# A gated delta-rule block with its MLP: the inversion of the 32x32 triangles issued on GpSimd instead of VectorE

### What does this kernel compute?

```python
# x: (1, 2048, 128) in float32; 8 heads, keys of 128, values of 32
q, k = l2norm(silu(conv4(x @ Wq))), l2norm(silu(conv4(x @ Wk)))
v = silu(conv4(x @ Wv))
alpha, beta = exp(-exp(A_log) * softplus(x @ Wa + dt_bias)), 2 * sigmoid(x @ Wb)
def step(state, inp):                      # once for each of 2048 positions, per head
    q_t, k_t, v_t, a_t, b_t = inp
    retained = einsum('bhvk,bhk->bhv', state, k_t)
    state = a_t * (state - b_t * retained k_t) + b_t * v_t k_t
    return state, einsum('bhvk,bhk->bhv', state, q_t)
out = rms_norm(out) * o_norm_w * silu(x @ Wg)
x = layernorm(x + out @ Wo)
x = layernorm(x + mlp(x))                  # three dense layers with weights of +1 and -1
```

### Which lines change?

The function `invert` moves from the VectorE block into the GpSimd block, with the same operations, shapes, waits and semaphore, and the GpSimd program takes the entries "invert" at the nominal times that VectorE used. The transfers around it and all other work stay as they are.

```diff
@@ GpSimd block @@
+            def invert(s, i):
+
+                base = INV * s
+                if i == 1:
+                    pool.wait_ge(unit_in, 16 * (s + 1))
+                    nc.gpsimd.memset(unit[:, :, :].rearrange("p i t -> p (i t)")[:, 0:B * B:B + 1], 1.0).then_inc(inv_step, 1)
+                n = B - 1 - i
+                cut = prod[:, 0:i * n].rearrange("p (r t) -> p r t", t=n)
+                pool.wait_ge(inv_step, base + 2 * i - 1)
+                nc.gpsimd.tensor_tensor(cut, over(unit[:, 0:i, i], n), unit[:, i, i + 1:B].unsqueeze(1).to_broadcast([P, i, n]),
+                                  ALU.mult).then_inc(inv_step, 1)
+                pool.wait_ge(inv_step, base + 2 * i)
+                nc.gpsimd.tensor_tensor(unit[:, 0:i, i + 1:B], unit[:, 0:i, i + 1:B], cut, ALU.add).then_inc(inv_step, 1)
+
...
+                elif name == "invert":
+                    invert(s, i)
                 elif name == "read":
                     stateg(CPG * s + i)
@@ VectorE block @@
-            def invert(s, i):
...
-            do = {"decay": decay, "scores": scores, "invert": invert, "turn": turn, "keys": keys,
+            do = {"decay": decay, "scores": scores, "turn": turn, "keys": keys,
```

### Where does the old version spend its time?

One profiled execution on the slowest core, in us unless ns is written; L12 is line 12 of the kernel. 1 busy time (PEld: TensorE's weight loads), 2 busy tenths in 40 slices (PEclk: granted clock), 3 DMA queues, 4 the chain that ended last, 5 costly groups with the idle time before them and its releaser, 6 DMA issues.

```text
span 682.1 us, 20387 instructions
## 1 busy us (share of the span) xinstructions
PE 574.0 (84%) x8774; PEld 491.9 (72%) x8774; DVE 349.9 (51%) x885; ACT 302.7 (44%) x531; POOL 151.7 (22%) x169
## 2 busy tenths in 40 slices
PE   4699989817999998899899989998897488898863
PEld 4588867716878887778788877787776477777753
DVE  0787223680243659643536596435457944435432
ACT  3343274112246653654666536546533325435332
POOL 1076723301421321113213211132121001001000
PEclk8599989977979999799999997999986655767665
DMA  5800001111000010210000102100001020000000
GB/s 177 250 28 2 2 8 22 36 35 30 2 14 10 14 45 10 46 27 2 18 11 17 42 9 46 27 3 17 10 16 42 9 56 17 10 2 10 9 9 5
DMA packets 49034, 19.50 MB, mean 29 GB/s; under 512 B 38064, under 2 KB 45488, under 8 KB 48944
## 3 DMA queue, kind: packets, MB, share of 16 engines
q1 hardware_dynamic: 48944, 18.20, 11.1%
HBM read 12.94 MB, written 5.24 MB: 27 GB/s over the span
## 4 chain that ended last, share of the span: by engine, by line
PE 66%; DVE 15%; issue 8%; ACT 4%; DMA 3%; SPq 2%; POOL 2%; DVEq 0%; POOLq 0%; ACTq 0%
PE bank L1170 21%; PE bank L1353 6%; PE recur_ps L1301 4%; PE bank L1198 4%; DVE prod L962 4%; DVE unit L965 3%; PE bank L1233 3%; PE recur_ps L1289 3%; PE bank L1260 3%; PE bank L1224 2%; PE recur_ps L1270 2%; PE recur_ps L1311 2%; PE recur_ps L1278 2%; PE bank L1234 2%; PE bank L1328 2%
## 5 line engine op out<-in xcount | busy, mean ns | idle before, releaser
L1170 PE MATMUL bank<-x,w_taps 128*128 128x256 f16 x1728 | 216.0, 279 | 6.4 <-DVE w_taps L877 5.9
L1170 PEld LDWEIGHTS bank<-x,w_taps 128*128 128x128 f16 x1728 | 164.3, 99 | 37.6 <-issue 9.9
L593 POOL TENSOR_TENSOR sq<-kq 128x512 f32<-128x512 f32 x64 | 67.6, 1057 | 304.5 <-ACT kq L692 298.4
L692 ACT ACTIVATE kq<-bank 128x512 f32<-128x512 f32 x64 | 38.2, 597 | 76.9 <-PE bank L1170 76.6
L1301 PEld LDWEIGHTS recur_ps<-sol,keyd 64*128 64x128 f32 x512 | 40.0, 234 | 10.1 <-issue 6.0
L984 DVE TENSOR_TENSOR keyd<-bank,dend 128x512 f32<-128x512 f32 x32 | 22.0, 690 | 48.2 <-PE bank L1260 48.2
L965 DVE TENSOR_TENSOR unit<-unit,prod 128x30 f32<-128x30 f32 (+14 forms) x120 | 44.4, 370 | 4.1
L1301 PE MATMUL recur_ps<-sol,keyd 64*128 64x32 f32 x512 | 43.7, 318 | 3.1 <-ACT sol L746 3.1
L1353 PE MATMUL bank<-h,w 128*128 128x128 f16 x512 | 44.1, 265 | 2.3 <-DVE h L1085 2.2
L962 DVE TENSOR_TENSOR prod<-unit 128x30 f32<-128x30 f32 (+14 forms) x120 | 43.3, 361 | 2.3
L1353 PEld LDWEIGHTS bank<-h,w 128*128 128x128 f16 x512 | 41.2, 123 | 3.4 <-issue 2.5
(11 more groups left out here) (148 smaller groups left out, 938.8 us busy)
## 6 DMA issues: line engine op xcount, KB each, us to landing
kq<-in_L_attn_conv_k SPq DMA_DIRECT2D x8, 256.0 KB, 9.8
kq<-in_L_attn_conv_q SPq DMA_DIRECT2D x8, 256.0 KB, 9.8
scratch<-nmat SPq DMA_DIRECT2D x64, 32.0 KB, 1.8
unit<-scratch SPq DMA_DIRECT2D x4, 512.0 KB, 3.3
scratch<-unit SPq DMA_DIRECT2D x16, 128.0 KB, 2.2
umat<-scratch SPq DMA_DIRECT2D x64, 32.0 KB, 2.0
nmat<-in_L_attn_x SPq DMA_DIRECT2D x4, 256.0 KB, 3.7
xres<-in_L_attn_x SPq DMA_DIRECT2D x16, 64.0 KB, 2.0
```

Source lines behind the costliest of these rows:

```text
L593: nc.gpsimd.tensor_tensor(sq[:, pos % 2, :].rearrange("p (n t) -> p n t", t=2 * C), src, src, ALU.mult).then_inc(sq_done, 1)
L692: nc.scalar.activation(batch_of(b, HEADS[pos]), ps, ACT.Silu, scale=1 / W_SCALE).then_inc(silu_done, 1)
L1170: last = mm(proj_bank[proj_use[b, pos] % 2][:, slot * BT:(slot + 1) * BT], w_taps[:, 2 * pos + slot, w_part, j, :], x16[:, x_part, b * BT ...
```

### How fast was the old version?

| what | before |
|---|---|
| median of three runs | 687.54 us (685.99 to 689.54) |
| the profiled execution | 683.81 us, span 682.1 us |
| PE busy | 574.0 us (84%) |
| DVE busy | 349.9 us (51%), of it 43.3 us in L962 and 44.4 us in L965 |
| POOL busy | 151.7 us (22%) |
| chain that ended last | PE 66%, DVE 15%, issue 8%, ACT 4%, DMA 3%, SPq 2%, POOL 2% |
| in that chain, L962 and L965 | 4% and 3% of the span |
| PE's wait at L1243 (first product of `cross1`) for the DVE transpose behind the inversion, 117 to 157 us | 16.6 us, once |
| PE's wait at L1320 for DVE's `o_t` (L1051) | 3.9 us in 246 to 290 us, 6.9 us in 513 to 556 us |

### What did the forecast say?

TensorE was taken to set the pace over most of the span (66% of the chain), with the first inversion exposed once in full. The terms 14 + 6 + 0, about 20 us lost, gave 707 us, range 692 to 730 us.

### What happened to the run time?

The kernel now needs 3.4% more time.

The kernel after took 709.76 us (median of 4 runs, 709.54 to 712.94), the kernel before, in runs beside it, 687.25 us (685.99 to 689.54). The ratio is 1.0344 with a 95% interval of 1.0308 to 1.038, so the change costs some 22 us. The traced executions are 707.8 and 682.1 us long; 25.7 us lie between them, some 3 us more than between the medians, because the traced execution of the kernel before was over 3 us faster than its median.

What follows compares the result with a forecast made beforehand.

Steps and rivals of the forecast that it cites:

- the exposed first inversion: First inversion: TensorE waits 16.6 us at its first cross product while VectorE runs 60 dependent operations, about 25 us.
- the work late in GpSimd's queue: Inversions 2 and 3: GpSimd goes from 6.5 to about 41 us of work in 39, so squares and decayed states come late.
- An operation at 0.48 us, 0.1 us for the wait between two: 35 us for an inversion: Inversion on GpSimd: mean 165 elements, 0.58 us per operation with the estimated wait, 35 us for 60, against 25 on VectorE.
- Four squares, 4 us, at the first inversion, and all of it reaches TensorE: 14 us: First inversion: slower operations plus four squares in the same queue, about 4 us, end it some 14 us later for TensorE.
- Two stretches with 3 us lost in each: Inversions 2 and 3, among chunks: late squares and decayed states lose 3 us in each.
- what GpSimd shares with VectorE: Something shared by both engines: beside a square, an addition of 108 elements took 1.08 us instead of about 0.27.
- The relief of VectorE: Inversions 2 and 3: VectorE gets back some 22 of 32 us busy time, returning at most TensorE's 4.7 us idle.
- The fourth stretch about even: Fourth stretch, TensorE busy 29.4 of 43 us: gain and loss about cancel, 0 us.
- The two sides that the prediction let cancel: Fourth stretch: a quicker VectorE against a slower GpSimd queue, together about 0 us.
- The way to the other side: Free waits on GpSimd, first inversion loses 8 us; VectorE returns 4, 4 and 6 us: 681 us; faster by over 0.5%: 0.08.

### Why was the prediction right, and where its terms were off?

The prediction was some 20 us lost, 707 us; it was 709.76 us, some 22 us lost. Its two reasons, the exposed first inversion and the work late in GpSimd's queue, hold with other weights. The sum is closer than its terms, which is in part luck: the three later inversions alone on GpSimd cost 11.6 us between medians, where the prediction had 6 us, and the parts measured one by one add up to 25.3 us, more than the whole.

**The main cause.** GpSimd takes longer for a chain of dependent operations that TensorE waits for once in full, and everything else that GpSimd has to deliver stands in the queue behind it: TensorE's waits for squares went from 2.1 to 45.4 us. With the first inversion alone on GpSimd the kernel took 701.43 us against 687.7 us, with the other three alone there 699.33 us. With all four on GpSimd, but the squares of the keys and queries computed by VectorE, it took 687.18 us (ratio 0.9988, 0.9956 to 1.0019), and the same move of the squares with the inversions on VectorE 690.4 us. With the first inversion on VectorE and the other three on GpSimd, the same move took the kernel from 699.33 to 679.84 us. So at inversions 2 and 3 it is mainly not the slowness of the operations that costs time, but the squares that wait behind them.

**An operation at 0.48 us, 0.1 us for the wait between two: 35 us for an inversion.** The size is right. In the first inversion of the kernel after, 125.6 to 163.1 us, GpSimd is busy 30.0 us with 61 instructions, some 0.5 us each, and the gaps between a step's end and the next start are 0.07 us (160.37 + 0.42 to 160.86 us in the chain of waits). With 3.1 us for three squares inside it the inversion takes 37.4 us instead of 25.0; without them it would be 34.3 us. The slope was assumed too low, 1.65 ns an element from squares and decayed states: the additions go from 250 ns for 30 elements to 689 ns for 240, so 2.1 ns each, and the products from 258 to 665 ns, 1.9 ns each. At the mean of 165 elements that hardly shows. VectorE's operations, where no GpSimd square ran beside them, took 0.21 and 0.41 us for 30 and 240 elements, 1.0 ns each. The Trainium skill, "GPSIMD Engine Reference", section 3.1, has about 2.6 cycles an element for an operation with two inputs on GpSimd against about 1 on VectorE; at its 1.2 and 0.96 GHz that is an estimate of 2.2 and 1.0 ns, and this trace agrees nearly, with 1.9 to 2.1 and 1.0 ns.

**Four squares, 4 us, at the first inversion, and all of it reaches TensorE: 14 us.** The 14 us were 10 us of slower steps and 4 us of squares. The mechanism is right; the size is right between medians of whole kernels (13.7 us with only this inversion on GpSimd, 701.43 against 687.7 us) and too small in the trace, where the stretch from the start of the first inversion to VectorE's first state update is 17.1 us longer. Of the 17.1 us, 9.3 are slower steps (34.3 against 25.0 us), 3.1 the three squares inside, and 4.7 come behind the inversion (27.1 us from its end to the first state update instead of 22.4). Of the last term the sum had only the fourth square, 1.0 us. The other 3.7 us were missing in it: the fourth square comes behind the last step, and TensorE's and VectorE's work in order behind it (norms, keys, reads) can no longer be done while the inversion runs. TensorE executes the first 84 instructions of this work there in 7.5 us (164.16 to 171.69 us, granted clock 0.56), where before it executed the same 84 in 4.5 us (134.87 to 139.36 us, granted clock 1.00) while the inversion ran. From these rows some 3 of the 3.7 us are the lower clock; that is an estimate, as no run changed the clock alone. With the squares on VectorE 11.6 us remain of the 17.1, 11.1 of them the inversion itself.

**Two stretches with 3 us lost in each.** Between the same two state updates around each of them, inversions 2 and 3 lost 4.9 and 4.2 us. The prediction named squares and decayed states that come late, and what GpSimd shares with VectorE; the runs single out the squares. TensorE waited 6.5 and 9.7 us for them in the two stretches, and once VectorE computes them, with the decayed states still in GpSimd's queue, the stretches take 58.3 and 58.1 us in one trace (58.2 and 64.4 in another), against 68.5 and 68.1 us with them on GpSimd and 63.6 and 63.9 us before the change. The relief of VectorE, put at no more than 4.7 us a stretch, shows only then: 5.3 and 5.8 us in the one trace, 5.4 us and none in the other. With the squares in GpSimd's queue the wait for them was larger.

**The fourth stretch about even.** The stretch around inversion 4 took 55.7 instead of 59.3 us, but most of this gain is not shown to come from the change: with the first inversion alone on GpSimd, and this one on VectorE as before, the stretch took 56.6 us. The granted clock goes with it, 0.59 in the trace before, 0.66 after and 0.65 in that kernel. There are no projections left, so no squares. The two sides that the prediction let cancel are both there: TensorE's waits for `o_t` went from 6.9 to 4.6 us and those for ScalarE's `sol` from 2.3 to 0.4 us, and a wait of 4.8 us for the transpose of the slower inverse is new. In every kernel with this inversion on GpSimd that wait lasts 3.7 to 5.5 us, so the slow operations are exposed here too. The rest of the kernel behind it took 2.8 us more than before, 113.0 us at a granted clock of 0.58 against 110.2 us at 0.61; but with only the squares moved and all inversions on VectorE it took 112.2 us at 0.58 as well, so most of this is not due to the change.

**What stays open.** The three later inversions alone on GpSimd cost 11.6 us between medians (8.7 to 13.9 as single times), and their trace shows 6.0 + 4.1 - 2.9 us in stretches 2 to 4; 2.8 us of the rest are a later start of inversion 1, ahead of the change. Why the start differs between executions wasn't tried. Nor is it known why, with all inversions on GpSimd and the squares on VectorE, the third stretch took 58.1 us in one trace and 64.4 us in the other; a wait of 2.2 us for the slow inverse is part of it.

The way to the other side, 681 us with no wait between operations and a VectorE that gives back 4 to 6 us in each later inversion, had the relief of the second and third inversion about right (5.3 and 5.8 us) and the rest wrong: the wait between operations was 0.07 us, the fourth inversion gave no 6 us, and the relief came only with the squares moved as well, as the two kernels with that second change show (687.18 us, and 679.84 us with the first inversion on VectorE too).

### What carries over to other kernels?

When work moves to an idler engine, ask first what that engine already delivers, and to whom: its own work is late by what now stands ahead of it in the queue, and a consumer that runs in order loses that time even where the moved work has slack. A serial chain needs the engine with the shorter operations where it is exposed; where there is slack the longer operations cost little, once nothing urgent shares their queue. Here the same three inversions cost 11.6 us with the squares behind them and, with the squares moved too, the kernel was 1% faster than before.

### What did the runs show of the hardware?

GpSimd and VectorE hold each other up, in both directions. In the kernel before, an addition of 108 elements on VectorE took 1.08 us beside a square on GpSimd and ended 0.13 us after it; without one it takes 0.27 us. The other direction, in the timeline of the kernel with all inversions on GpSimd and the squares on VectorE:

```profile
135.39 0.82 DVE L977 TENSOR_TENSOR sq<-kq 128x512 f32<-128x512 f32 x1 [1.94 <-ACT kq L709]
135.73 0.90 POOL L631 TENSOR_TENSOR unit<-unit,prod 128x198 f32<-128x198 f32 x1
136.71 0.56 POOL L628 TENSOR_TENSOR prod<-unit 128x210 f32<-128x210 f32 x1
137.35 0.59 POOL L631 TENSOR_TENSOR unit<-unit,prod 128x210 f32<-128x210 f32 x1
138.02 0.57 POOL L628 TENSOR_TENSOR prod<-unit 128x220 f32<-128x220 f32 x1
138.07 0.69 DVE L997 TENSOR_TENSOR keyd<-bank,dend 128x512 f32<-128x512 f32 x1 [1.87 <-PE bank L1275]
```

The addition of 198 elements that begins while VectorE squares from SBUF takes 0.90 us and ends 0.42 us after the square, the one of 210 elements behind it takes 0.59 us. Both readings fit an instruction that stands until the other has ended. While VectorE scales keys out of PSUM (`bank`, 0.69 us), GpSimd's product of 220 elements takes its usual 0.57 us, and the scaling its usual 0.69 us. The Trainium skill, "SBUF — State Buffer", section "Who interferes with whom", says that a VectorE instruction with two inputs in SBUF contends with a GpSimd instruction that reads SBUF, and that one with at most one such input, outside the two-port modes, does not; these rows agree. Such collisions are also why taking three squares of 1.04 us off GpSimd shortened the first inversion from 37.4 to only 36.1 us: its operations were busy 31.4 us instead of 30.0 us, as three of them beside squares took 0.80, 1.01 and 0.90 us instead of 0.37, 0.53 and 0.57 us. On VectorE the collisions show in part in the kernel after: `rhs`, both inputs in SBUF, took 471 ns in the mean, 478 before, but the square of the outputs (`osq`) 486 instead of 425 ns and their gating 465 instead of 415 ns. What this costs the kernel was not measured apart.

TensorE's clock is a second price of the exposed wait. Over the stretch from the start of the first inversion to the first state update the granted clock was 0.82 before and 0.71 after. The 32 small products that sum the squares took 1.87 us at 164.16 us, behind 10.26 us of idleness and with a granted clock of 0.50 from 163 to 168 us, that is 1.2 GHz; the same number had taken 1.10 us at 112.90 us, with a granted clock of 1.00 (2.4 GHz).
